# Four-layer graph network: scores of two lanes in one pass of TensorE, leaky ReLU on ScalarE, dot product with an accumulated output

## The chip, the cores and the metric

The kernel runs on the 8 cores of one Trainium2 chip, each with its own share of the batch and no exchange between them. The metric is the device time of the slowest core in microseconds. Five engines of a core matter: TensorE (PE; its weight loads are listed apart as PEld), VectorE (DVE), ScalarE (ACT), GpSimd (POOL) and SyncE (SP), which here only issues transfers.

## The reference

`x` is 64 graphs x 128 nodes x 256 features and `adj` 64 x 128 x 128. Four layers follow each other, each as `x = layernorm(x + layer(x, adj))`. The two that the change touches most are the first two, and of the third one reduction:

```python
# layer 0: attention with a leaky ReLU, then a diffusion of two steps
sj = Xw @ aw[:d, 0];  si = Xw @ aw[d:, 0]          # Xw = X @ Wv + bv
e = leaky_relu(sj[:, None, :] + si[:, :, None] + ab[0], negative_slope=0.2)
alpha = A * exp(e)
transition = alpha / (sum(alpha, -1) + 1e-12)
H = relu(sum over k of (transition^k X) @ Wk[k] + bk[k])
# layer 1: eight heads of 32, tanh in place of a softmax
Xp = X @ Wp + bp                                    # per head h: n x 32
Xc = Xp @ C_h^T
attn = tanh(A * (Xc @ Xp^T))                        # per head: 128 x 128
out = relu(concat over h of attn @ Xp)
# layer 2: w = sum(scores * A, -1) is taken as the dot product of q and A k; softmax over nodes; w * v
# layer 3: three graph convolutions with relu between them
```

## The kernel before

Each core has 8 graphs, in four **lanes** of two graphs (`G = 2`). A lane owns two of the eight banks of PSUM (`t.ps`); features lie on partitions in two chunks of 128 (`C = 2`). Products with weights are made from a high and a low part of each operand (`product`, L348 to L352, three matmuls of one pass each); products between activations are plain fp32 (L451, L473, L491, L515, L525, L626). ScalarE and VectorE bring results out of PSUM: `evacuate` (L857 to L860) writes the high part or a copy, `lo_part` (L1077 to L1080) the low part.

There is no scheduler at run time. For each engine the program lists its steps in one order that was written out (`a_scores(l0, 0)`, `a_x1t(l2)`, ...), and semaphores hold a step until what it needs is there; an engine never passes a waiting instruction. The steps that the change and the prediction speak of, with lines of the profile:

- First layer. `a_y2` (PE) makes the node terms of the attention, `a_si` (L429) spreads one of them over a row of the bank, `a_z` on VectorE adds the other one and a constant (L1161) and takes max(0.2 z, z) (L1166), `a_exp` on ScalarE (L885), `a_alpha` on VectorE (L1173), `a_rsum` and `a_rt` (L436, L444) the row sums and their reciprocals, `a_trans` (L1185), then the two steps of diffusion `a_ty2` (L451) and `a_tz` (L473), with `a_xw1` and `a_xw0` as products of the raw features beside them.
- Layernorm, four times per lane: `a_sum` (L1126), `norm_stats` (L1091), `norm_aggr` (L1098 and L1100; L1098 is a one-element memset, the spacer), `norm_eps` (L1107), a power on GpSimd (L1429), `norm_rows` (L1114).
- Second layer. `a_x1t` turns the rows (L373), `a_xpt` (L350 to L352 with `split1` on the right), `a_xct` (L491), `a_xp` (L499). `a_scores(t, k)` (L515) makes the scores of heads 2k and 2k+1 of each chunk: 8 matmuls with 32 rows of contraction, one row group of the array for each head, into the lane's two banks. `a_scores` on VectorE (L1195), called the mask below, multiplies them by the adjacency; `a_tanh` on ScalarE (L913); `a_xht` (L525), four heads side by side in four column groups; `a_xh` (L535).
- Third layer. `b_x2t`, `b_qkv` (L350 to L352 with 384 columns), `c_ak` (L554), `c_wsum` on VectorE as a product (L1205) and a sum (L1208), `c_wt` (L562), `c_wmin` (L1213), `c_exp` on ScalarE (L927, L929), `c_wnorm`, `c_weigh` (L1226).
- Fourth layer: `c_ax` and `c_h2` (L380), `c_h1`, `c_s2` (L580 to L585), `c_s3`, `c_out` (L626), `c_sum` (L1244), and the stores.

Weights are split once, a section at a time: `split_weights(n)` on ScalarE (L855) and `lo_of_weights(n)` on VectorE (L1075). `has_weights(n)` makes TensorE's next step wait for both.

## Time and profile before

| what | value |
|---|---|
| median of 3 runs | 119.99 us (118.82, 120.09, 119.99) |
| profiled execution, its own time | 118.45 us |
| its span, slowest core | 116.7 us (8 cores: 116.0 to 116.7 us) |
| PE busy | 108.0 us (93%) |
| DVE busy | 83.5 us (72%) |
| ACT busy | 63.0 us (54%) |
| POOL busy | 18.1 us (15%) |
| granted TensorE clock, mean of the slowest core | 0.992 |

The span is from the first to the last instruction of the slowest core; 1.75 us of the profiled execution lie around it. A share of the whole span is a mean over stages: which engine holds the others up has to be read stage by stage, and a busy PE is partly the modelled ends of pipelined matmuls.

### The profile page before, as it was taken

How to read it: one execution, taken by the hardware profiler on the slowest of the kernel's cores; microseconds unless marked ns; L12 is line 12 of the kernel's file. 1: busy time of each engine (PE TensorE's matmuls, PEld its weight loads, DVE VectorE, ACT ScalarE, POOL GpSimd, SP SyncE). 2: the span in 40 equal slices, each digit the busy share in tenths (PEclk: the TensorE clock that was granted, in tenths of full speed). 3: DMA queues.
4: the chain of work that ended last, by engine and by line, in shares of the span. 5: the costliest groups of instructions: out<-in, count | busy, mean ns of one | idle time of the engine just before them, and what ended most of it. 6: DMA issues, size and time to landing. Idle time of an engine off the chain costs nothing.

```text
span 116.7 us, 2478 instructions; the slowest of 8 cores (116.0 to 116.7 us)
## 1 busy us (share of the span) xinstructions
PE 108.0 (93%) x944; PEld 99.7 (85%) x944; DVE 83.5 (72%) x252; ACT 63.0 (54%) x142; POOL 18.1 (15%) x34
## 2 busy tenths in 40 slices
PE   5989999999999999999999999999989999999900
PEld 5989989999999997978987868989979999999700
DVE  0415895068866479944999999988989972479990
ACT  2715640733043557596958377138759687967200
POOL 6000700000302040200022020220130100014260
PEclk9999999999999999999999999999999999999996
DMA  2998999500000000000000000000000000002204
GB/s 73 208 263 249 336 268 191 189 0 3 0 0 6 0 0 8 0 0 6 0 0 0 6 0 0 0 0 6 3 0 0 0 6 0 0 0 87 93 15 164
DMA packets 5462, 6.35 MB, mean 54 GB/s; under 512 B 838, under 2 KB 4166, under 8 KB 5452
## 3 DMA queue, kind: packets, MB, share of 16 engines
q1 hardware_dynamic: 5020, 5.68, 16.8%
q10 hardware_dynamic: 432, 0.53, 2.0%
q8 instruction: 7, 0.11, 0.4%
q14 instruction: 3, 0.02, 0.1%
HBM read 5.16 MB, written 1.05 MB: 53 GB/s over the span
## 4 chain that ended last, share of the span: by engine, by line
PE 45%; DVE 28%; DMA 7%; ACT 5%; POOL 5%; issue 4%; SPq 2%; POOLq 1%; DVEq 0%
DMA w_raw<-in_wraw 7%; PE ps L350 5%; DVE space L1114 5%; PE ps L352 5%; PE ps L351 5%; POOL rs L1429 5%; DVE st L1091 4%; PE ps L380 4%; DVE space L1195 4%; PE ps L515 3%; PE ps L451 3%; PE ps L473 2%; DVE space L1244 2%; DVE space L1226 2%; PE ps L373 2%
## 5 line engine op out<-in xcount | busy, mean ns | idle before, releaser
L1429 POOL TENSOR_TENSOR rs<-ve,neg_half 128x2 f32<-128x2 f32 (+1 forms) x20 | 14.0, 701 | 85.4 <-DVE ve L1107 85.4
L350 PE MATMUL ps<-w_hi,split 128*128 128x256 f32 (+2 forms) x64 | 20.5, 320 | 0.0
L351 PE MATMUL ps<-w_lo,split 128*128 128x256 f32 (+2 forms) x64 | 18.9, 295 | 0.0
L352 PE MATMUL ps<-w_hi,split 128*128 128x256 f32 (+2 forms) x64 | 18.8, 294 | 0.0
L860 ACT ACTIVATE space<-ps 128x512 f32<-128x512 f32 x20 | 11.7, 596 | 11.8 <-PE ps L451 7.7
L1114 DVE TENSOR_SCALAR space<-space,mv,rs 128x256 f32<-128x256 f32 x32 | 11.9, 407 | 2.8 <-POOL rs L1429 2.5
L1091 DVE BATCH_NORM_STATS2 st<-space 128x6 f32<-128x256 f32 x32 | 12.4, 418 | 0.3
L350 PEld LDWEIGHTS ps<-w_hi,split 128*128 128x128 f32 x64 | 12.2, 191 | 0.3 <-issue 0.2
L351 PEld LDWEIGHTS ps<-w_lo,split 128*128 128x128 f32 x64 | 12.1, 190 | 0.2
L352 PEld LDWEIGHTS ps<-w_hi,split 128*128 128x128 f32 x64 | 12.1, 189 | 0.0
L1195 DVE TENSOR_TENSOR space<-ps,space 128x1024 f32<-128x1024 f32 x8 | 9.6, 1217 | 2.9 <-PE ps L515 2.9
L913 ACT ACTIVATE space<-space 128x1024 f32<-128x1024 f32 x8 | 8.4, 1056 | 3.9 <-DVE space L1195 3.8
L1080 DVE TENSOR_TENSOR split<-ps,split 128x512 fp32r<-128x512 f32 x12 | 8.2, 686 | 2.9 <-ACT split L860 2.9
L350 PE MATMUL ps<-split,w_lo 128*128 128x256 f32 x32 | 9.8, 307 | 0.1
L860 ACT ACTIVATE split<-ps 128x512 fp32r<-128x512 f32 x12 | 7.2, 598 | 3.6 <-PE ps L373 2.1
L380 PE MATMUL ps<-space 128*128 128x128 f32 x64 | 8.7, 279 | 0.4 <-ACT space L860 0.3
L352 PE MATMUL ps<-split,w_hi 128*128 128x256 f32 x32 | 9.0, 281 | 0.0
L351 PE MATMUL ps<-split,w_hi 128*128 128x256 f32 x32 | 9.0, 281 | 0.0
L1075 DVE TENSOR_TENSOR w_lo<-w_raw,w_hi 128x512 fp32r<-128x512 f32 (+3 forms) x11 | 6.5, 593 | 3.1 <-ACT w_hi L855 3.1
L515 PEld LDWEIGHTS ps<-space 32*128 32x128 f32 x128 | 7.3, 186 | 1.4 <-issue 0.8
L1238 DVE TENSOR_TENSOR split<-space,split 128x512 fp32r<-128x512 f32 x8 | 5.5, 687 | 4.2 <-ACT split L940 3.4
L515 PE MATMUL ps<-space 32*128 32x128 f32 x128 | 8.5, 283 | 0.0
(95 smaller groups left out, 241.6 us busy)
## 6 DMA issues: line engine op xcount, KB each, us to landing
w_raw<-in_wraw SPq DMA_DIRECT2D x5, 256.0 KB, 7.3
space<-in_x SPq DMA_DIRECT2D x4, 256.0 KB, 6.1
out<-space SPq DMA_DIRECT2D x8, 128.0 KB, 1.9
space<-in_xT SPq DMA_DIRECT2D x3, 256.0 KB, 7.5
space<-in_aT SPq DMA_DIRECT2D x4, 128.0 KB, 7.1
w_raw<-in_wraw SPq DMA_DIRECT2D x1, 384.0 KB, 7.0
wv_cols<-in_wvT ACTq DMA_DIRECT2D x1, 262.5 KB, 6.5
w_raw<-in_wraw ACTq DMA_DIRECT2D x2, 128.0 KB, 3.6
```

The costliest lines, as they stand in the source:

```text
L350: pe.matmul(dst, left[1], right[0], start=start, stop=False, skip_group_check=True)
L351: pe.matmul(dst, left[0], right[1], start=False, stop=False, skip_group_check=True)
L352: return pe.matmul(dst, left[0], right[0], start=False, stop=stop, skip_group_check=True)
L380: mm = pe.matmul(t.quarter(bank, c * G + b), rows[:, b, c * P:(c + 1) * P], t.adj[:, b, :], start=True, stop=True)
L515: mm = pe.matmul(t.quarter(q % 2, c * G + b), t.xp_t[rows_q, c, b, :], t.xc_t[rows_q, c, b, :], start=True, stop=True)
L860: act.activation(dst, t.bank(bank), copy).then_inc(ready, 1)
L913: act.activation(t.attn[:, q], t.attn[:, q], ACT.Tanh).then_inc(attn_ready, 1)
L1080: dve.tensor_tensor(dst, t.bank(bank), hi.bitcast(F32), ALU.subtract).then_inc(ready, 1)
L1091: op = dve.bn_stats(t.st[n][:, b, :], y[:, b, :])
L1114: op = dve.tensor_scalar(dst[:, b, :], y[:, b, :], t.mv[n][:, b, 0:1], t.rs[n][:, b:b + 1], ALU.subtract, ALU.mult)
L1195: dve.tensor_tensor(t.attn[:, 2 * k:2 * k + 2].rearrange("p q c b n -> p (q c) (b n)"), t.ps.rearrange("p q (c m) -> p (q c) m", c=C), adj ...
L1429: pool.tensor_tensor(t.rs[n][:, part], t.ve[n][:, part], neg_half[:, part], ALU.pow)\
```

## The change

Four things change, and with them the order in which every engine's steps are written.

1. The scores of two lanes are issued together. Each call takes the heads 0 and 1 of one lane and 2 and 3 of the other, so that four row groups stand one behind the other, into four banks. Turn 1 takes the other halves. The wait of turn 0 is for lane `u` (1 or 3), that of turn 1 for the masks of both lanes in turn 0.
2. The leaky ReLU of the first layer goes from VectorE (two passes over 128 x 256) to ScalarE: `Prelu` straight from the bank, one call for each graph, with the column term as bias. VectorE now only adds the constant to that column (128 x 2).
3. `c_wsum` makes product and sum in one instruction for each graph, with an accumulated output.
4. The spacer in `norm_aggr` is gone.

```diff
+    def heads(self, turn):
+        first = 2 * (turn ^ (self.n % 2))
+        return range(first, first + 2)
+    def masked(self, turn):
+        return 4 * (self.n // 2) + 2 * turn + self.n % 2 + 1
...
-            def a_scores(t, k):
-                if k == 0:
-                    pe.wait_ge(xct_ready, t.at(1))
-                    pe.wait_ge(xp_ready, t.at(1))
+            def a_scores(t, u, turn):
+                if turn == 0:
+                    pe.wait_ge(xct_ready, u.at(1))
+                    pe.wait_ge(xp_ready, u.at(1))
                 else:
-                    pe.wait_ge(score_ready, t.at(2, 1))
+                    pe.wait_ge(score_ready, u.masked(0))
                 for c in range(C):
                     for b in range(G):
-                        for q in (2 * k, 2 * k + 1):
-                            rows_q = slice(DH * q, DH * q + DH)
-                            mm = pe.matmul(t.quarter(q % 2, c * G + b), t.xp_t[rows_q, c, b, :],
-                                           t.xc_t[rows_q, c, b, :], start=True, stop=True)
+                        for lane in (t, u):
+                            for q in lane.heads(turn):
+                                rows_q = slice(DH * q, DH * q + DH)
+                                mm = pe.matmul(lane.quarter(q % 2, c * G + b), lane.xp_t[rows_q, c, b, :],
+                                               lane.xc_t[rows_q, c, b, :], start=True, stop=True)
                 mm.then_inc(score_mm, 1)
...
+            def a_leaky(t):
+                act.wait_ge(si_mm, t.at(1))
+                act.wait_ge(sj_ready, t.at(1))
+                for b in range(G):
+                    op = act.activation(t.zrelu[:, b, :], t.side[:, 0, b * P:(b + 1) * P], ACT.Prelu,
+                                        bias=t.sj[:, b:b + 1], alpha=SLOPE)
+                op.then_inc(zrelu_ready, 1)
...
-                dve.memset(t.spacer[:, graphs[0]:graphs[0] + 1], 0.0)
...
-            def a_z(t):
-                ...
-                dve.scalar_tensor_tensor(t.zsum, s_i, z_const[:, 0:1],
-                                         t.y2[:, :, D:D + 1].broadcast_to([P, G, P]),
-                                         ALU.add, ALU.add).then_inc(zsum_ready, 1)
-                dve.wait_ge(zsum_ready, t.at(1))
-                dve.scalar_tensor_tensor(t.zrelu, t.zsum, SLOPE, t.zsum, ALU.mult, ALU.max)\
-                   .then_inc(zrelu_ready, 1)
+            def a_sj(t):
+                dve.wait_ge(y2_ready, t.at(1))
+                dve.wait_ge(z_const_ready, 1)
+                dve.tensor_scalar(t.sj[:], t.y2[:, :, D], z_const[:, 0:1], None, ALU.add).then_inc(sj_ready, 1)
...
-                dve.scalar_tensor_tensor(t.qak, t.qk[:, :, 0:E], -E ** -0.5, t.ps[:, :, QKVW:QKVW + E],
-                                         ALU.mult, ALU.mult).then_inc(qak_ready, 1)
-                dve.wait_ge(qak_ready, t.at(1))
-                dve.reduce_sum(t.wsum[:], t.qak, AX_X).then_inc(wsum_ready, 1)
+                for b in range(G):
+                    op = dve.scalar_tensor_tensor(t.qak[:, b, :], t.qk[:, b, 0:E], -E ** -0.5,
+                                                  t.ps[:, b, QKVW:QKVW + E], ALU.mult, ALU.mult,
+                                                  accum_out=t.wsum[:, b:b + 1])
+                op.then_inc(wsum_ready, 1)
```

The order shows three places on which the prediction rests. In these rows `space0` to `space3` are the four lanes' work space, and `split2_1` or `st0_3` carry the lane as their last or first figure.

First, TensorE around the first scores, before (lines L515, L373, L499, L491):

```order
L515 MATMUL ps<-space0 128x128 [waits xp_ready,xct_ready]
L515 MATMUL ps<-space0 128x128 x7
L373 MATMUL ps<-ident,space2 128x128 [waits ln0_out_ready]
L373 MATMUL ps<-ident,space2 128x128 x3
L499 MATMUL ps<-ident,space1 128x128 [waits xpt_ready]
L499 MATMUL ps<-ident,space1 128x128 x3
L491 MATMUL ps<-space1,c_t 128x256 [waits xpt_ready]
L491 MATMUL ps<-space1,c_t 128x256
L515 MATMUL ps<-space0 128x128 [waits score_ready]
L515 MATMUL ps<-space0 128x128 x7
L515 MATMUL ps<-space1 128x128 [waits xp_ready,xct_ready]
L515 MATMUL ps<-space1 128x128 x7
```

and in the changed kernel, the start of the first block of scores (now L523) and what follows it (L480 is lane 3's second step of diffusion, L357 to L359 products with weights):

```order
L458 MATMUL ps<-space3 128x256 [waits trans_ready]
L458 MATMUL ps<-space3 128x256
L523 MATMUL ps<-space0 128x128 [waits xp_ready,xct_ready]
L523 MATMUL ps<-space0 128x128
L523 MATMUL ps<-space1 128x128 x2
...
L380 MATMUL ps<-ident,space2 128x128 [waits ln0_out_ready]
L380 MATMUL ps<-ident,space2 128x128 x3
L472 MATMUL ps<-bias_rows,ones_r 128x512 [waits trans_ready,xa_lo_ready,xa_hi_ready]
...
L480 MATMUL ps<-space3 128x256 [waits zed_ready]
L480 MATMUL ps<-space3 128x256
L523 MATMUL ps<-space0 128x128 [waits score_ready]
```

Lane 0's scores moved from a place of their own to one behind lane 1's `a_xct` and `a_xp`; lane 3's `a_xw0` and `a_tz` moved from before all scores to between the two turns of lanes 0 and 1.

Second, VectorE around the masks of lanes 1 and 2, before (L1195 mask, L1080 low part, L1126 to L1107 lane 0's second layernorm):

```order
L1195 TENSOR_TENSOR space0<-ps,space0 128x1024 [waits score_mm]
L1195 TENSOR_TENSOR space1<-ps,space1 128x1024 [waits score_mm]
L1080 TENSOR_TENSOR split3_1<-ps,split3_1 128x512 [waits x1_hi_ready]
L1195 TENSOR_TENSOR space1<-ps,space1 128x1024 [waits score_mm]
L1195 TENSOR_TENSOR space2<-ps,space2 128x1024 [waits score_mm]
L1075 TENSOR_TENSOR w_lo<-w_raw,w_hi 128x512 [waits w5_hi_ready]
L1126 SCALAR_TENSOR_TENSOR space0<-ps,space0 128x512 [waits xh_mm]
```

and in the changed kernel (mask L1205, low part L1097, L1142 `a_sum`, L1130 `norm_rows`, L1092 low part of weights):

```order
L1205 TENSOR_TENSOR space0<-ps,space0 128x1024 [waits score_mm]
L1123 TENSOR_SCALAR ve0_3<-mv0_3 128x2 [waits ln0_mv_ready]
L1092 TENSOR_TENSOR w_lo<-w_raw,w_hi 128x768 [waits w4_hi_ready]
L1130 TENSOR_SCALAR space3<-space3,mv0_3,rs0_3 128x256 [waits ln0_rs_ready]
L1130 TENSOR_SCALAR space3<-space3,mv0_3,rs0_3 128x256
L1205 TENSOR_TENSOR space1<-ps,space1 128x1024 [waits score_mm]
L1097 TENSOR_TENSOR split3_1<-ps,split3_1 128x512 [waits x1_hi_ready]
L1142 SCALAR_TENSOR_TENSOR space0<-ps,space0 128x512 [waits xh_mm]
...
L1130 TENSOR_SCALAR space0<-space0,mv1_0,rs1_0 128x256 [waits ln1_rs_ready]
L1205 TENSOR_TENSOR space2<-ps,space2 128x1024 [waits score_mm]
L1205 TENSOR_TENSOR space3<-ps,space3 128x1024 [waits score_mm]
```

Lane 2's first mask moved from before lane 0's second layernorm to behind it, and now stands with lane 3's; lane 3's first `norm_rows` moved from before lane 0's second mask to behind that mask and the low part of weight section 4.

Third, TensorE at the first layer's node terms of lane 1, before:

```order
L350 MATMUL ps<-w_hi,split1_0 128x258 [waits xa_lo_ready,xa_hi_ready]
L351 MATMUL ps<-w_lo,split1_0 128x258
L352 MATMUL ps<-w_hi,split1_0 128x258
L350 MATMUL ps<-w_hi,split1_0 128x258
L351 MATMUL ps<-w_lo,split1_0 128x258
L352 MATMUL ps<-w_hi,split1_0 128x258
L429 MATMUL ps<-ident,space0 128x128 [waits y2_ready,w2_lo_ready,w2_hi_ready]
```

and in the changed kernel:

```order
L357 MATMUL ps<-w_hi,split1_0 128x258 [waits xa_hi_ready,xa_lo_ready,w2_lo_ready,w2_hi_ready]
L358 MATMUL ps<-w_lo,split1_0 128x258
L359 MATMUL ps<-w_hi,split1_0 128x258
L357 MATMUL ps<-w_hi,split1_0 128x258
L358 MATMUL ps<-w_lo,split1_0 128x258
L359 MATMUL ps<-w_hi,split1_0 128x258
L436 MATMUL ps<-ident,space0 128x128 [waits y2_ready]
```

The wait for weight section 2 moved six matmuls ahead.

## Rows read from the trace of the kernel before

**Rows 1.** Busy time by stage: stretch, PE, PEld, DVE, ACT, POOL (instructions), clock, DMA.

```profile
42.00:54.20 12.20, 11.77 (x149) 10.09 (x149) 8.18 (x18) 8.94 (x16) 2.02 (x2) 1.00 0.01 2
54.20:93.00 38.80, 37.88 (x375) 34.06 (x372) 36.44 (x111) 24.67 (x63) 4.96 (x8) 1.00 0.00 1
```

**Rows 2.** Groups by line and shape: busy us, mean ns of one | idle before.

```profile
L515 PE MATMUL ps<-space 32*128 32x128 f32 x128 | 8.5, 283 | 0.0
L1195 DVE TENSOR_TENSOR space<-ps,space 128x1024 f32<-128x1024 f32 x8 | 9.6, 1217 | 2.9 <-PE ps L515 2.9
L1161 DVE SCALAR_TENSOR_TENSOR space<-ps,z_const,space 128x256 f32<-128x256 f32 x4 | 1.9, 482 | 4.4 <-PE ps L429 4.3
L1098 DVE MEMSET spacer<- 1x1 f32 x20 | 1.2, 59 | 0.0
L1205 DVE SCALAR_TENSOR_TENSOR space<-space,ps 128x128 f32<-128x128 f32 x4 | 1.1, 282 | 0.0
L1208 DVE TENSOR_REDUCE wsum<-space 128x2 f32<-128x128 f32 x4 | 1.1, 287 | 0.1
L929 ACT ACTIVATE space<-ps,wmin 128x128 f32<-128x128 f32 x8 | 2.8, 359 | 0.0
L929 ACT ACTIVATION_READ_ACCUMULATOR space<-ps,wmin 128x1 f32 x8 | 1.6, 202 | 0.0
```

**Rows 3.** PE in order of time, 56.8 to 59: start, duration, what, count.

```profile
56.85 1.16 PE L515 MATMUL ps<-space 32*128 32x128 f32 x16
57.94 1.08 PE L525 MATMUL ps<-space 128*32 128x128 f32 x32
```

**Rows 4.** PE and DVE at the front, in order of time.

```profile
11.97 0.99 DVE L1075 TENSOR_TENSOR w_lo<-w_raw,w_hi 128x512 fp32r<-128x512 f32 x1 [0.73 <-ACT w_hi L855]
12.62 0.28 PE L350 MATMUL ps<-w_hi,split 128*128 128x258 f32 x1
16.01 0.28 PE L352 MATMUL ps<-w_hi,split 128*128 128x256 f32 x1
16.41 0.61 PE L436 MATMUL ps<-ones,space 128*128 128x1 f32 x4
```

**Rows 5.** PE in order of time, 37 to 44: lengths by start to start.

```profile
37.30 0.39 PE L465 MATMUL ps<-bias_rows,ones_r 128*128 128x512 f32 x1
38.95 0.60 PE L373 MATMUL ps<-ident,space 128*128 128x128 f32 x4
39.38 1.03 PE L473 MATMUL ps<-space 128*128 128x256 f32 x4
43.07 1.16 PE L515 MATMUL ps<-space 32*128 32x128 f32 x16
```

**Rows 6.** Groups that make up lane 3's way: busy us, mean ns of one | idle before.

```profile
L1126 DVE SCALAR_TENSOR_TENSOR space<-ps,space 128x512 f32<-128x512 f32 x8 | 5.5, 682 | 0.5 <-PE ps L473 0.3
L1091 DVE BATCH_NORM_STATS2 st<-space 128x6 f32<-128x256 f32 x32 | 12.4, 418 | 0.3
L1114 DVE TENSOR_SCALAR space<-space,mv,rs 128x256 f32<-128x256 f32 x32 | 11.9, 407 | 2.8 <-POOL rs L1429 2.5
L1080 DVE TENSOR_TENSOR split<-ps,split 128x512 fp32r<-128x512 f32 x12 | 8.2, 686 | 2.9 <-ACT split L860 2.9
L1075 DVE TENSOR_TENSOR w_lo<-w_raw,w_hi 128x768 fp32r<-128x768 f32 x1 | 0.9, 949 | 0.0
L860 ACT ACTIVATE split<-ps 128x512 fp32r<-128x512 f32 x12 | 7.2, 598 | 3.6 <-PE ps L373 2.1 <-PE ps L380 1.3
L1429 POOL TENSOR_TENSOR rs<-ve,neg_half 128x2 f32<-128x2 f32 x12 | 9.3, 778 | 70.1 <-DVE ve L1107 70.1
```

**Rows 7.** DVE in order of time, 54 to 59 [idle before, and its releaser].

```profile
54.21 2.36 DVE L1195 TENSOR_TENSOR space<-ps,space 128x1024 f32<-128x1024 f32 x2 [2.71 <-PE ps L515]
58.95 1.22 DVE L1195 TENSOR_TENSOR space<-ps,space 128x1024 f32<-128x1024 f32 x1
```

**Rows 8.** Whom DVE waited for from 54.2 to 93: us, times, longest.

```profile
DVE space L1114 <- POOL rs L1429: 0.6, 2, 0.3
```

More of the change, by code:

```diff
@@ L107, in __init__ @@
         first.at = late
-        self.zsum = first.take(G, P)
         self.zrelu = first.take(G, P)
@@ L718, in _ @@
-            has_c()
-            a_xw0(l2, 1)
-            has_weights(3)
-            a_tz(l2)
+            has_weights(3)
+            a_xw1(l3, 0)
+            a_xw0(l2, 0)
+            a_xw0(l2, 1)
+            a_xw1(l3, 1)
+            a_x1t(l0)
+            a_tz(l2)
+            a_x1t(l1)
+            a_rsum(l3)
+            a_xpt(l0)
+            a_xpt(l1)
+            a_xct(l0)
+            a_xp(l0)
+            a_rt(l3)
+            a_xct(l1)
+            a_xp(l1)
             a_ty2(l3)
-            a_xpt(l0)
+            a_scores(l0, l1, 0)
@@ L724, in _ @@
+            a_x1t(l2)
             a_xw0(l3, 0)
             a_xw0(l3, 1)
-            a_x1t(l1)
             a_tz(l3)
-            a_xct(l0)
-            a_xp(l0)
-            a_xpt(l1)
-            a_scores(l0, 0)
-            a_x1t(l2)
-            a_xp(l1)
-            a_xct(l1)
-            a_scores(l0, 1)
-            a_scores(l1, 0)
+            a_scores(l0, l1, 1)
+            a_xpt(l2)
+            has_weights(4)
+            a_xct(l2)
             a_x1t(l3)
-            a_xpt(l2)
             a_xht(l0, 0)
@@ L740, in _ @@
             a_xht(l0, 1)
+            a_xpt(l3)
+            a_xh(l0)
             a_xp(l2)
-            a_xct(l2)
-            a_scores(l1, 1)
-            a_scores(l2, 0)
-            a_xh(l0)
-            a_xpt(l3)
-            a_scores(l2, 1)
+            a_xp(l3)
+            a_xct(l3)
+            has_weights(5)
+            a_scores(l2, l3, 0)
             a_xht(l1, 0)
             a_xht(l1, 1)
-            a_xp(l3)
-            a_xct(l3)
+            b_x2t(l0)
             a_xh(l1)
-            b_x2t(l0)
+            a_scores(l2, l3, 1)
@@ L984, in _ @@
-            a_zed(l2)
-            a_x1_hi(l0)
-            a_zed(l3)
+            a_zed(l1)
+            a_y2(l3)
+            a_zed(l2)
+            a_leaky(l3)
+            a_exp(l3)
+            a_x1_hi(l0)
+            split_weights(4)
+            a_x1_hi(l1)
             a_xpt(l0)
-            split_weights(6)
-            a_x1_hi(l1)
+            a_xpt(l1)
             a_xct(l0)
             a_xp(l0)
-            a_xpt(l1)
-            split_weights(5)
+            a_xct(l1)
+            a_xp(l1)
@@ L994, in _ @@
+            a_zed(l3)
             a_x1_hi(l2)
-            a_xp(l1)
-            a_xct(l1)
             a_tanh(l0, 0)
+            a_tanh(l1, 0)
+            a_xpt(l2)
             a_tanh(l0, 1)
             a_x1_hi(l3)
-            a_xpt(l2)
+            a_xct(l2)
             a_xht(l0)
+            a_tanh(l1, 1)
+            a_xpt(l3)
             a_xp(l2)
-            a_xct(l2)
-            a_tanh(l1, 0)
-            a_tanh(l1, 1)
-            a_tanh(l2, 0)
-            a_xpt(l3)
-            a_xht(l1)
@@ L1273, in _ @@
-            a_sum(0, l0)
-            norm_stats(0, l0)
-            norm_aggr(0, l0)
-            a_rrec(l2)
-            norm_eps(0, l0)
-            lo_of_weights(3)
-            a_trans(l2)
-            norm_rows(0, l0)
+            norm_stats(0, l0)
+            lo_of_weights(3)
+            a_rrec(l2)
+            norm_aggr(0, l0)
+            a_sum(0, l1)
+            a_trans(l2)
+            lo_of_weights(6)
+            norm_eps(0, l0)
+            norm_stats(0, l1)
+            norm_rows(0, l0)
```

302 lines of the change are left out of this document (147 added, 155 removed).

## The prediction

> **What bounds the kernel now.** I read the busy time by stage first. It shows two engines near their limit, not one. From 42 to 54 us TensorE is busy for 11.77 of 12.20 us and VectorE for 8.18; from 54.2 to 93 us TensorE has 37.88 of 38.8 us and VectorE 36.44 [rows 1]. So the stage in which most scores are made has VectorE at 94%, and what TensorE saves there counts only as far as VectorE also gets its work sooner. The groups by line come second: the scores (L515) take 8.5 us of TensorE, and the masks that read them (L1195) 9.6 us of VectorE [rows 2]. The change shortens the first and leaves the second as it is. Third, the order of time: VectorE's last long wait for TensorE is 2.71 us and ends at 54.21 us [rows 7]; after it VectorE waits little, 0.6 us for GpSimd's power [rows 8] and 0.2 us for scores (2.9 in all less 2.71) [rows 2, 7]. The end is therefore set by when VectorE begins its closed stretch and by how much work lies in it, up to about 93 us; then by TensorE, whose remaining products are not changed.
>
> **Scores.** Now 16 matmuls of one turn go two abreast: from 56.85 to the next group at 57.94, 1.09 us for 8 steps and the change of shape [rows 3]. That four can go abreast is seen in L525, which uses four column groups: 32 matmuls, 8 steps, 1.08 us [rows 3]. So I price a block of 32 scores at 1.1 us: four blocks are 4.4 us against 8.5 [rows 2], 4.1 us less on TensorE. The other end is no gain, if row groups do not run four abreast: 2.0 us a block.
>
> The Trainium skill, "TensorE: Matmul & The Clock Gate", Part 3 (measured speedup), gives 3.07 for four row tiles in place of 4. By that, an estimate from this page, a block would take about 1.4 us and the gain would be 2.8 us; no run here shows four row groups yet.
>
> **The front.** TensorE now waits for weight section 2 ahead of lane 1's second product. Its low part ends at 11.97 + 0.99 = 12.96 us and the product begins at 12.62 [rows 4]: 0.34 us lost. Against it, the row sums (L436) begin at 16.41, where the matmul before them, at 16.01, lets the next start 0.12 later: a stall of 0.28 us for lane 0's alpha [rows 4]. That stall goes, because the leaky ReLU no longer takes two VectorE passes (0.48 us the first [rows 2], the second no longer) but two ScalarE calls of 128x128 from the bank with a bias, at most 0.36 us each as L929's [rows 2], and the addition to a 128x2 column on VectorE. For the other lanes VectorE stood idle there (4.4 us ahead of L1161 [rows 2]), so up to 3.9 us less of it are worth nothing, and ScalarE's 2.9 us more (8 x 0.36) lie in an engine that from 42 us on is busy for two thirds of the time [rows 1] and before that less; the changed program's order holds one table load, as the one before, so the new function calls for none. I add 0.15 us for lane 0's reciprocal, now behind lane 3's low part. Net +0.2 us; ends -0.3 and +0.6.
>
> **Lane 3's way, the term that decides.** Before lanes 0 and 1 can be scored together, lane 1 must have both its operands, and lane 3's raw product (1.65 us, 37.30 to 38.95) and second diffusion step move behind the first block [rows 5]. The first block starts at about 43.07 - 1.65 - 0.9 for what moves behind it (the step is 1.03 with its tail), + 1.3 for lane 1's `a_xct` and `a_xp` moved ahead (taken as 0.9, like the step, and 0.43, like a turn of rows, 38.95 to 39.38), + 0.2 from the front: 42.0 us, an estimate like all times that follow. The block (1.1), a turn of rows (0.43), the product (1.65) and the step (1.03) put lane 3's result at 46.2 [rows 3, 5]. Two masks (2.36 [rows 7]) are done by 45.7, so the second block is not held up. But VectorE's order now has, one behind the other for lane 3: sum 0.68, statistics 0.84, aggregates some 0.3 (two instructions smaller than a statistic), lane 0's second mask 1.2, the low part of weight section 4 0.95, rows 0.81 [rows 2, 6]: 51.0 us. TensorE stands behind this with lane 2's `a_xct`, which waits for that same weight section, and lane 3's turn of rows; I expect it idle for 1 to 1.5 us there. Then the turn 0.6, ScalarE's high part 0.6, the low part 0.69, `a_xpt` 1.5 (the raw product without its bias), lane 0's `a_xh` 0.6 [rows 5, 6], with 0.05 us at each hand-over: VectorE begins lane 0's second layernorm at 55.3. Sum, statistics, aggregates and section 5's low part bring it to 57.9; it then waits 0.78 us for GpSimd [rows 6], since no mask is left to do in between: the next one needs both lane 2 and lane 3. At 58.65 it has done what the kernel before has done at 58.95 [rows 7], except one mask of 1.18 us. VectorE is 0.9 us behind, although TensorE has less to do. Ends: 0 (every hop here 5% shorter) and 1.9 (a wait of one more step).
>
> The Trainium skill, "TensorEngine Tiling (Array Packing)", section "PSUM Bottleneck", states that tiling speeds up TensorE but not the evacuation of PSUM, which may become the bottleneck. By that rule the 4.1 us are lost up to the masks; the trace agrees, with masks of 9.6 us beside scores of 8.5 [rows 2].
>
> **Inside VectorE's closed stretch.** Spacers: 59 ns each [rows 2]; the 7 ahead of 93 us that nothing hides are worth at most 0.4 us, and could be 0.4 us dearer if the aggregate pays for the wait itself; I take -0.2. The dot product: product 0.28 and sum 0.29 now [rows 2]. After: two products of 128x64, at most 0.28 and by half the width some 0.21, each with a read of the accumulator, whose price on VectorE is not in this trace; 0.06 (a one-element memset) and 0.20 (ScalarE's read) bound it [rows 2]. Per lane 0.54 to 0.96 against 0.57; for four -0.1 to +1.6; I take +0.1, nearest to the memset, since both are VectorE's smallest work. The remaining waits, 0.8 us [rows 2, 7, 8], I take to vanish, as lane 0 now leads and its rows are ready early: -0.8; ends 0 and -0.8.
>
> **Sum.** +0.9 - 0.2 + 0.1 - 0.8 = 0.0 us. The 4.1 us of TensorE turn into waits of TensorE. The profiled execution took 118.45 us, 1.5 us under the median of the runs (119.99) and 0.4 under the lowest; the runs lie in two groups, so I set the forecast on the mean of all four times: **119.3 us**. Its own range is 117.8 to 120.6: the ends above, some of which will offset each other, and the 0.7 us by which either group lies off the mean.
>
> **Rivals.**
> A. TensorE is the bound after all. For it: 37.88 of 38.8 us busy even where VectorE is full [rows 1]. Then the end moves by 4.1 - 0.2 = 3.9 us: 115.4; if the waits at lane 3 eat half, 117.3. It needs lane 2's first mask to begin before about 57 us.
> B. Slower: pairing starves VectorE. Place: VectorE's idle time between lane 3's low part and lane 2's first mask, which I put at 2.1 us ahead of 55.3 and 0.8 ahead of 58.65. If lane 2's mask begins later than 60.5 us (my estimate is 59.4), the 0.8 us of later waits no longer pay it back and the whole delay passes to the end: 1.9 - 0.2 + 0.1 = +1.8 us, 121.1. For it: VectorE has nothing else to do then. Against: lane 0 alone sets the first product of the third layer.
> C. The change doesn't do what it says: row groups run two abreast. Each block is 0.9 us longer; the first of each pair stands on VectorE's way: +1.8 us less the 0.8 of waits, 120.3. Against it: column groups go four abreast [rows 3].
>
> **Chances.** Forecast 0.46, A 0.28, B 0.17, C 0.09. One per cent, about what a measurement of this kernel can tell from no change, is 1.2 us, so under 118.8 is faster. The forecast spreads 0.09 faster, 0.33 same, 0.04 slower; A 0.27 faster and 0.01 same; B 0.14 slower and 0.03 same; C 0.05 slower and 0.04 same. Together 0.36 faster, 0.41 same, 0.23 slower. The range 116.0 to 121.2 us leaves out the best part of A and the worst of B, under 2 in 10.
>
> **What would show it.** Scores: L523's 128 matmuls at about 4.4 us busy, four starting together (C: 8 us or more). Lane 3: a TensorE gap of over 1 us at L498 for lane 2 near 49 to 50 us, and VectorE idle ahead of L1142 near 55 us; without these gaps A is right. Lane 2's first mask at 59.4 us: under 57 speaks for A, over 60.5 for B. VectorE from there to 93 us still 93% busy or more. An accumulator read of VectorE listed beside L1216 gives its price. ScalarE still with one table load. The forecast is wrong if TensorE's idle time between 42 and 70 us stays where it was, which would pass the saved time on to the end.

## The result, and the profile after

The change took 120.3 us in the median of 20 runs, the kernel before 118.83 us in the median of 20 runs beside them: 1.0069 of its time, interval [1.0036, 1.0102]. The medians alone lie further apart (1.5 us), since more of the change's runs fall into the upper of two groups of times. The forecast was no change (119.3 us); it came out 0.7% slower. That 120.3 us still lies inside the forecast's own range of 117.8 to 120.6 is due to the width of the range, not to the working. The profiled execution took 120.75 us, its span 118.9 us.

In what follows a core's span counts as **undisturbed** if it is less than 1.1 us above the kernel's median span, else as **long**; spans of 127 us and more, nearly all from executions with a whole die slower, are left out everywhere, though two cores each in `lane3_early`, `old_tail` and `moves_two_abreast` stay under that mark in such executions and count as long.

```profile
core 0: 116.6 us, clock 0.983
core 1: 116.5 us, clock 0.991
core 2: 118.9 us, clock 0.982
core 3: 117.1 us, clock 0.992
core 4: 116.7 us, clock 0.997
core 5: 116.9 us, clock 0.989
core 6: 118.1 us, clock 0.982
core 7: 116.6 us, clock 0.987
```

These are span and mean granted clock of each core in the profiled execution of the change. Two cores are long; before had none (116.0 to 116.7 us). The mean clock does not single them out: core 0 has 0.983 as well. So there are two questions: why every core is a little longer, and what cores 2 and 6 have.

The stages on an undisturbed core (core 0) that answer [rows 1] (columns as there):

```profile
42.00:54.20 12.20, 10.23 (x139) 8.53 (x133) 9.25 (x15) 7.10 (x11) 1.33 (x1) 1.00 0.01 1
54.20:93.00 38.80, 36.47 (x377) 32.39 (x377) 34.87 (x111) 24.77 (x64) 5.68 (x8) 1.00 0.01 1
```

TensorE, busy for 11.77 and 37.88 us before, has 10.23 and 36.47 us: 3 us more idle in the same stretches. The groups by line that answer [rows 2], same core:

```profile
L523 PE MATMUL ps<-space 32*128 32x128 f32 x128 | 4.7, 282 | 1.0 <-ACT space L864 0.9
L1205 DVE TENSOR_TENSOR space<-ps,space 128x1024 f32<-128x1024 f32 x8 | 9.6, 1216 | 1.3 <-PE ps L523 1.2
L891 ACT ACTIVATE space<-ps,sj 128x128 f32<-128x128 f32 x8 | 2.5, 361 | 1.4 <-PE ps L436 1.1 <-DVE sj L1176 0.3
L869 ACT ACT_TABLE_LOAD x1 | 1.3, 1283 | 2.1 <-issue 2.1
L1216 DVE SCALAR_TENSOR_TENSOR space<-space,ps 128x64 f32<-128x64 f32 x8 | 1.4, 217 | 0.0
L1216 DVE DVE_READ_ACCUMULATOR space<-space,ps 128x1 f32 x8 | 0.7, 84 | 0.0
```

The scores fell from 8.5 to 4.7 us, the masks stayed at 9.6. A Prelu call is 361 ns (0.36 at most was expected), still with one table load. The accumulator read of VectorE is 84 ns, so a lane's dot product is 2 x (217 + 84) = 602 ns against 282 + 287 = 569 before.

Where TensorE now waits, in order of time (core 0, start, duration, what, idle before and its releaser), the second block of scores of lanes 0 and 1 first, to set against [rows 3, 5]:

```profile
45.72 1.17 PE L523 MATMUL ps<-space 32*128 32x128 f32 x32
49.81 1.10 PE L498 MATMUL ps<-space,c_t 128*128 128x256 f32 x4 [1.30 <-DVE w_lo L1092]
53.25 0.36 PE L357 MATMUL ps<-split,w_lo 128*128 128x256 f32 x1 [0.49 <-DVE split L1097]
58.28 1.17 PE L523 MATMUL ps<-space 32*128 32x128 f32 x32 [0.92 <-ACT space L864]
```

and VectorE over the same time, against [rows 7]:

```profile
48.76 0.95 DVE L1092 TENSOR_TENSOR w_lo<-w_raw,w_hi 128x768 fp32r<-128x768 f32 x1
50.29 0.74 DVE L1130 TENSOR_SCALAR space<-space,mv,rs 128x256 f32<-128x256 f32 x2 [0.58 <-POOL rs L1440]
55.38 0.69 DVE L1142 SCALAR_TENSOR_TENSOR space<-ps,space 128x512 f32<-128x512 f32 x1 [2.28 <-PE ps L543]
58.60 0.73 DVE L1130 TENSOR_SCALAR space<-space,mv,rs 128x256 f32<-128x256 f32 x2 [0.81 <-POOL rs L1440]
59.51 2.35 DVE L1205 TENSOR_TENSOR space<-ps,space 128x1024 f32<-128x1024 f32 x2 [0.17 <-PE ps L523]
```

This is lane 3's way as forecast: the gap at L498, VectorE idle ahead of 55.38 (said: 55.3), lane 2's first mask at 59.51 (said: 59.4).

The two long cores differ at the front. Core 2 by stretch (columns as in [rows 1]), and the same stretch on core 0:

```profile
12.20:15.60 3.40, 3.40 (x18) 3.40 (x18) 1.92 (x4) 1.12 (x2) 1.89 (x2) 0.50 0.97 280
12.20:15.60 3.40, 3.40 (x30) 3.36 (x30) 2.28 (x4) 3.05 (x9) 1.61 (x2) 1.00 0.96 302
```

On core 2 the granted clock was 0.50, the lower of its two levels, from 12.2 to 15.6 us: 18 matmuls where core 0 did 30. What TensorE did before that (core 2, then core 0, at `start()`, L648):

```profile
9.14 1.05 PE L648 MATMUL ps<-wv_cols 128*128 128x2 f32 x8 [0.98 <-DMA wv_cols<-in_wvT]
...
8.27 0.95 PE L648 MATMUL ps<-wv_cols 128*128 128x2 f32 x8
```

On core 2 the matmul before had started at 7.88 us and TensorE then waited for a transfer; core 6 likewise (1.09 us from start to start). On core 0 it was 0.12 us.

### The profile page after: what moved, and what is told of

Same layout as the page of the kernel before. It is cut to its first block, busy times and chain, and to the rows that moved or that the text cites. A ratio compares the mean times of both kernels' runs of the same rounds, so it can differ in the third digit from the quotient of the medians.

```text
span 118.9 us, 2472 instructions; the slowest of 8 cores (116.5 to 118.9 us)
## 1 busy us (share of the span) xinstructions
PE 106.8 (90%) x944; PEld 97.7 (82%) x944; DVE 79.2 (67%) x236; ACT 65.4 (55%) x150; POOL 18.1 (15%) x34
## 4 chain that ended last, share of the span: by engine, by line
PE 59%; DVE 23%; DMA 6%; ACT 4%; issue 2%; POOL 2%; ACTq 1%; POOLq 0%; DVEq 0%
PE ps L357 8%; PE ps L359 8%; PE ps L358 8%; DMA wv_cols<-in_wvT 6%; PE ps L387 5%; DVE space L1205 4%; DVE space L1130 4%; DVE st L1108 4%; PE ps L480 3%; PE ps L523 3%; PE ps L458 3%; PE ps L593 2%; PE ps L588 2%; PE ps L589 2%; DVE split L1097 2%
## 5 line engine op out<-in xcount | busy, mean ns | idle before, releaser
L357 PE MATMUL ps<-w_hi,split 128*128 128x256 f32 (+2 forms) x64 | 21.3, 332 | 0.4 <-DVE split L1097 0.3
L358 PE MATMUL ps<-w_lo,split 128*128 128x256 f32 (+2 forms) x64 | 19.6, 306 | 0.0
L359 PE MATMUL ps<-w_hi,split 128*128 128x256 f32 (+2 forms) x64 | 19.6, 306 | 0.0
L357 PEld LDWEIGHTS ps<-w_hi,split 128*128 128x128 f32 x64 | 12.8, 200 | 1.3 <-issue 1.0
L1130 DVE TENSOR_SCALAR space<-space,mv,rs 128x256 f32<-128x256 f32 x32 | 12.0, 407 | 2.8 <-POOL rs L1440 2.7
L358 PEld LDWEIGHTS ps<-w_lo,split 128*128 128x128 f32 x64 | 12.9, 201 | 0.3
L359 PEld LDWEIGHTS ps<-w_hi,split 128*128 128x128 f32 x64 | 12.8, 200 | 0.0
L1205 DVE TENSOR_TENSOR space<-ps,space 128x1024 f32<-128x1024 f32 x8 | 9.6, 1216 | 1.3 <-PE ps L523 1.2
L1097 DVE TENSOR_TENSOR split<-ps,split 128x512 fp32r<-128x512 f32 x12 | 8.2, 687 | 2.8 <-ACT split L864 2.5
L357 PE MATMUL ps<-split,w_lo 128*128 128x256 f32 x32 | 9.5, 297 | 0.5 <-DVE split L1097 0.5
L1092 DVE TENSOR_TENSOR w_lo<-w_raw,w_hi 128x512 fp32r<-128x512 f32 (+3 forms) x11 | 6.1, 561 | 5.5 <-ACT w_hi L859 5.5
L953 ACT ACTIVATE split<-ps,wv_cols 128x256 fp32r<-128x256 f32 x16 | 6.7, 476 | 4.3 <-PE ps L359 2.3
L359 PE MATMUL ps<-split,w_hi 128*128 128x256 f32 x32 | 9.0, 281 | 0.0
L387 PEld LDWEIGHTS ps<-space 128*128 128x128 f32 x64 | 7.9, 191 | 0.7 <-DVE space L1130 0.5
L859 ACT ACTIVATE w_hi<-w_raw 128x512 fp32r<-128x512 f32 (+3 forms) x11 | 5.9, 532 | 4.6 <-DMA w_raw<-in_wraw 4.1
```

What stands on the lines that cost most here:

```text
L357: pe.matmul(dst, left[1], right[0], start=start, stop=False, skip_group_check=True)
L358: pe.matmul(dst, left[0], right[1], start=False, stop=False, skip_group_check=True)
L359: return pe.matmul(dst, left[0], right[0], start=False, stop=stop, skip_group_check=True)
L387: mm = pe.matmul(t.quarter(bank, c * G + b), rows[:, b, c * P:(c + 1) * P], t.adj[:, b, :], start=True, stop=True)
L953: op = act.activation(dst[:, m], t.half(1, m), ACT.Relu, bias=(b1_c, b2_c)[n - 1][:, m:m + 1])
L1097: dve.tensor_tensor(dst, t.bank(bank), hi.bitcast(F32), ALU.subtract).then_inc(ready, 1)
```

## The experiments

Three theories. **W**: what the four abreast saves on TensorE is lost in waiting for lanes 2 and 3. **S**: a steady cost on every core, wherever it lies. **H**: more half-clock stretches, through the new front (H': they follow the wait ahead of `start()`, in either kernel).

For every kernel, from its profiled cores without a half-clock stretch before 100 us, the mean time from the first `a_si` (which takes the jitter of the front out) to three marks: the first `c_s3`, the end of the last `c_out`, and the end of the span; then the mean undisturbed span over all runs (uncertain by 0.02 to 0.05 us) and the long spans. Runs of before beside each kernel had 116.2 every time (116.17 to 116.21). The last column is the time against those runs, each with an interval of 0.003 to 0.007 to either side.

| kernel | c_s3 | c_out | end | undisturbed span | long | time to before |
|---|---|---|---|---|---|---|
| before (`before_again`) | 73.80 | 97.45 | 102.88 | 116.23 | 9 of 96 | 1.0013 |
| the change (`after_again`) | 73.65 | 97.65 | 103.18 | 116.63 | 13 of 92 | 1.0091 |
| `old_front` | 73.66 | 97.65 | 103.19 | 116.57 | 8 of 96 | 1.0027 |
| `two_abreast` | 75.29 | 99.29 | 104.77 | 118.30 | 1 of 48 | 1.0142 |
| `early_wv` | 73.61 | 97.60 | 103.07 | 116.59 | 6 of 96 | 0.9999 |
| `lane3_early` | 72.88 | 96.86 | 102.42 | 115.86 | 12 of 84 | 1.0031 |
| `no_leaky` | 74.06 | 98.04 | 103.51 | 116.98 | 5 of 80 | 1.0065 |
| `old_small` | 73.97 | 97.76 | 103.43 | 116.74 | 11 of 80 | 1.0019 |
| `old_tail` | 73.63 | 97.29 | 102.76 | 116.18 | 5 of 78 | 0.9972 |
| `half_after` | 72.90 | 96.89 | 102.44 | 115.83 | 6 of 80 | 0.9957 |
| `half_before` | 73.02 | 96.66 | 102.07 | 115.36 | 1 of 32 | 0.9896 |
| `all_moves` | 72.79 | 96.44 | 101.80 | 115.04 | 0 of 48 | 0.9869 |
| `moves_one_queue` | 72.83 | 96.48 | 101.94 | 115.23 | 3 of 96 | 0.9919 |
| `moves_two_abreast` | 75.17 | 98.81 | 104.23 | 117.15 | 3 of 94 | 1.0041 |
| `before_early_wv` | 73.91 | 97.55 | 102.92 | 116.05 | 1 of 96 | 0.9982 |

The traces that stand ahead and in the result give these marks: before 73.88, 97.52 and 102.97, the change 73.66, 97.64 and 103.18. The 20 runs of the result have undisturbed spans of 116.88; the runs of before beside them have no spans on record.

**before_again.** No edit.

> The kernel before, unchanged, so that the span of every core is listed for it over as many executions as for the change. Of the change's 160 core spans 25 lie above 117.75 us; the other 135 have the median 116.8. In the profiled execution of the change the long cores are those on which TensorE was granted half its clock from about 11.4 or 12.2 us for 3.4 us. Theory H (the half-clock stretch has become more frequent through the change's front): here at most 10 of 160 spans above 117.75, the others at a median of 116.4, time 118.8. Theory S (the half-clock stretch comes by chance, as often before as after, and the change costs 0.4 to 0.5 us on every core): 20 to 30 of 160 above 117.75, the others at 116.4.

Long: 9 of 96, and 18 of 232 in the runs of before beside it; undisturbed 116.2. By the fixed mark of the expectation, 117.75 us, it is 5 of 96, which is H's side; but before's spans start 0.4 us lower, so that mark asks more of them. The change is longer on undisturbed cores: by 0.40 us in spans (116.63), by 0.30 from the first `a_si` to the end (0.20 against the earlier trace of before). So the steady cost of S is there; its other half, that long spans are as frequent before as after, is not shown, and H stays possible.

**after_again.** No edit.

> The change, unchanged, beside the three that follow and beside runs of before on the same chip. On the chip of the runs so far before's core spans without a half-clock stretch had the mean 116.21 us, the change with the old front 116.57. Theory S (a steady cost on every core): mean 116.6 to 116.8 here. Theory H (the front makes the half-clock stretch more frequent): 12% to 16% of the core spans long, against 8% of before's and of the old front's; if under 10% are long here too, the 25 of 160 of the first runs were chance.

120.28 us, 1.0091 [1.0032, 1.0151]; undisturbed 116.63, the lower end of S. Long 13 of 92, 14%, as H has it; before beside it had 20 of 234.

**old_front.**

```diff
 VectorE:  -lo_of_weights(0, 0) xa_lo(l0, [0]) lo_of_weights(0, 1) xa_lo(l0, [1]) start() lo_of_weights(1, 0)
           -start_bias() lo_of_weights(1, 1) lo_of_weights(1, 2)
           +xa_lo(l0, [0]) lo_of_weights(0, 0) xa_lo(l0, [1]) lo_of_weights(0, 1) lo_of_weights(1, 0) start()
           +lo_of_weights(1, 1) lo_of_weights(1, 2) start_bias()
 ScalarE:  xa_hi(l0, [c]) ahead of split_weights(0, c) again
 TensorE:  has_consts() ahead of has_weights(1), has_weights(2) behind a_y2(l1, 1) again
```

> The change with the front of the program in the order of before on VectorE, ScalarE and TensorE (up to the wait for weight section 2); all else as changed. Theory H: at most 10 of 160 core spans above 117.75 us instead of 25, the median of the others 116.6 (0.2 us back, the y2 products start 0.1 us earlier), time 119.2, ratio to before 1.002 to 1.005. Theory S: 20 to 30 of 160 above, the others still at 116.8, time 120.3, ratio 1.006 to 1.010.

From the first `a_si` on nothing changes (103.19 against 103.18). Long spans 8% as in before, but 8 of 96 by the expectation's mark too, between H's 6 at most and S's 12 at least: pointing to H, not proving it.

**two_abreast.**

```diff
-for c in range(C):
-    for b in range(G):
-        for lane in (t, u):
+for lane in (t, u):
+    for c in range(C):
+        for b in range(G):
             for q in lane.heads(turn):
```

> The change with each block of scores issued lane after lane, so that two row groups stand side by side and not four; the order of all else and every wait as changed. Theory W (what four abreast saves on TensorE has become waiting for VectorE's chains of lanes 2 and 3): the four blocks take 2.1 us each instead of 1.17 us, 3.8 us more of TensorE, and the time rises by under 1.5 us, to 120.5 to 121.8, since TensorE waits some 4 us between 42 and 93 us in the change against 1.3 us before. Rival P (TensorE's sum still sets the end, other waits ate the gain): the time rises by 3 to 4 us, to 123.5 to 124.

120.38 us, 1.0142 [1.0082, 1.0201]: slower than the change by 1.6 us to the end mark (the medians are close because only 1 of 48 spans is long here). A block took, on TensorE,

```profile
42.05 1.72 PE L523 MATMUL ps<-space 32*128 32x128 f32 x32
```

1.72 us for 32 matmuls two abreast, not 2.1; from start to next start the four blocks cost 6.60 us against 4.41. So the row groups do run four abreast, and of 2.2 us 1.6 reach the end. W's bound of 1.5 was a little low; P's 3 to 4 us rested on a wrong block. Some 0.7 of each us of TensorE's work thus still reaches the end: the saving is not simply lost in waiting, as W has it.

**early_wv.**

```diff
-act.dma_start(wv_cols[:], wvT)
+act.dma_start(wv_cols[:, 0:D], wvT[:, 0:D])    # ScalarE's queue
+sp.dma_start(wv_cols[:, D:], wvT[:, D:])       # SP's queue, ahead of section 1
...
-wait_ge(wv_loaded, 16)                         # in each of its users
+wait_ge(wv_loaded, 32)
```

> The change with the transfer of wv_cols in two halves, one on each of the two queues, ahead of the two chunks of weight section 1 on SP's queue, so that start() on TensorE should not wait for it (on the two cores of the profile with the half clock TensorE had stood idle 1.26 and 1.09 us ahead of start(), on the other six 0.12 to 0.84). Theory H': that idle time is what the half-clock stretch follows: no core waits over 0.8 us ahead of start(), at most 5 of 160 core spans above 117.75 us, time 118.9 to 119.3. Rival: the idle time is not its cause: 15 to 30 of 160 above, time 120 to 120.5. If section 1 comes late instead, the first y2 product starts after 10.6 us and the clean spans grow.

On all 8 profiled cores TensorE had 0.12 us ahead of `start()` and no half-clock stretch; median 118.79 us. Long were 6 of 96, where the expectation (5 of 160) had 3 at most, and five of these lie 2.5 to 4.9 us above, another size than the stretches seen. For H', with that remainder unexplained; times of 122.8 and 123.5 us in runs of before and of the change are of the same size.

**lane3_early.**

```diff
 VectorE:  +norm_eps(0, l3)
            a_scores(l0, 1)
           -norm_eps(0, l3) lo_of_weights(4)
            norm_rows(0, l3) a_scores(l1, 1) a_x1_lo(l3)
           +lo_of_weights(4)
 TensorE:  has_weights(4) from ahead of a_xct(l2) to ahead of b_qkv(l0, 0)
```

> The change with two moves that leave every instruction as it is. VectorE: norm_eps of lane 3 goes ahead of the mask of lane 0's second half (1.2 us), and the low part of weight section 4 (0.95 us) behind lane 3's x1_lo, into the 2.28 us in which VectorE then idles; TensorE: the wait for section 4 goes from ahead of lane 2's a_xct to ahead of b_qkv, its first user. Theory W (TensorE's saving of the four-abreast scores is lost in waiting for lanes 2 and 3 between 49 and 59 us, 1.30 + 0.49 + 0.92 us): lane 3's way becomes some 1.5 to 2 us shorter, lane 2's wait 1.30 becomes 0.9 or less, lane 3's 0.92 goes, and the spans fall by 1.0 to 2.0 us, to a mean under 115.8: faster than before. Rival B (VectorE's masks and sums set the pace from 59 us on, so an earlier start only lets TensorE wait later): the spans fall by under 0.4 us.

0.76 us faster than the change to the end mark, and shorter than before in undisturbed spans (115.86); under the 1.0 that W had asked for, over B's 0.4. In time it is no faster than before (119.31 us, 1.0031 [0.999, 1.0073]), with 12 of 84 spans long. TensorE's waits (core 1):

```profile
49.12 1.13 PE L498 MATMUL ps<-space,c_t 128*128 128x256 f32 x4 [0.93 <-ACT space L910]
52.19 0.36 PE L357 MATMUL ps<-split,w_lo 128*128 128x256 f32 x1 [0.50 <-DVE split L1097]
57.19 1.06 PE L523 MATMUL ps<-space 32*128 32x128 f32 x28 [0.89 <-ACT space L864]
```

The wait of 1.30 us became 0.93 with another releaser: ScalarE's `a_xpt` was next behind the weight section. The other two stayed, though W had lane 3's 0.92 go. That is why a wait of 1.3 us was not worth 1.3.

**no_leaky.**

```diff
-ScalarE: a_leaky(t): Prelu from the bank, twice a lane; VectorE: a_sj(t)
+VectorE: a_z(t) as before, ahead of a_alpha(t)
```

> The change with the leaky ReLU of the first layer back on VectorE as before (a sum and a maximum of 128 x 256 each), in place of the two Prelu passes on ScalarE; the row of the sum stands on VectorE at the latest place that its user allows. Theory W: ScalarE's two passes of 0.3 us each for two graphs against VectorE's two do not lie on the way that sets the end, time within 0.2 us of the change. Rival L (the leaky ReLU on ScalarE is what costs): faster than the change by 0.3 us or more. Rival F (it frees VectorE for lanes 2 and 3): slower by 0.5 to 1 us, since VectorE gets back 4 x 0.7 us ahead of the first block of scores.

0.33 us slower than the change to the end mark, between W's 0.2 and F's 0.5: the leaky ReLU on ScalarE is a small gain.

**old_small.**

```diff
+dve.memset(t.spacer[...], 0.0)                      # ahead of bn_aggr
-for b in range(G): scalar_tensor_tensor(..., accum_out=t.wsum[:, b:b + 1])
+scalar_tensor_tensor(t.qak, ...); reduce_sum(t.wsum[:], t.qak)
```

> The change with the spacers back ahead of the statistics' aggregation and with the dot product of the second layer as a product and a reduction again. Predicted for these two edits: spacers -0.2 us, accumulated dot +0.1 us; so by the sum 0.1 us slower than the change, bounds -0.2 to +0.5. Rival: the accumulated dot product costs more (an extra read of the accumulator behind each graph's pass), then this kernel is faster than the change by 0.2 us or more.

0.25 us slower to the end mark, 0.11 in the spans. The two edits together gain a little, as the sum had it.

**old_tail.**

```diff
 TensorE from c_wt(l3), ScalarE from c_exp(l3), VectorE from c_wsum(l3) on: the order of before
```

> The change, but from lane 3's c_wt on TensorE, its c_exp on ScalarE and its c_wsum on VectorE the instructions stand in the order of before. By the traces so far the change begins its first c_s3 0.16 us earlier than before (87.01 against 87.17 us) and still ends its last c_out 0.19 us later and VectorE's last rows 0.43 us later. Theory E (the new order of the last 24 us costs 0.35 to 0.6 us): mean span of the cores without the half-clock stretch 0.3 to 0.6 us under the change's, about 116.1 to 116.3 where before has 116.2. Rival: the end only follows from what comes before, under 0.15 us.

0.42 us off the change, all of it behind `c_s3` (73.63 there against 73.65): theory E. Undisturbed spans 116.18, before's 116.21. VectorE's longest wait for TensorE from 93 us to the end (core 2; us, times, longest), first in the change:

```profile
DVE space L1255 <- PE ps L634: 2.9, 1, 2.9
```

and in `old_tail` (before has the same 0.7 at its L1244):

```profile
DVE space L1255 <- PE ps L634: 0.7, 1, 0.7
```

In the change VectorE has done its low parts when the last outputs come, then has the sums and statistics of lanes 2 and 3 close together. But that wait is not the loss itself: 0.36 of the 0.42 us lie ahead of the end of the last `c_out`, on TensorE. Between the first `c_s3` and that end TensorE stands idle for 0.04 us in either order; the same matmuls take longer from start to next start (`c_ax` and `c_h2` 0.23 us in all, `c_out` 0.19, the high parts of the products 0.13, `c_s3` 0.10; the low parts 0.24 us less).

**half_after and half_before.**

```diff
-dve.tensor_tensor(t.attn[:, q]..., t.ps..., adj, ALU.mult)                  # 1024 columns
+dve.tensor_tensor(t.attn[:, q]...[:, :, 0:P], t.ps...[:, :, 0:P], adj, ...) # 512 columns
...
+pool.memset(t.attn...[:, 2:, 1, :], 0.0)                                    # each lane, GpSimd
+act.wait_ge(filled, t.n + 1)                                                # ahead of the tanh
```

> The change with masks of half the columns (the first graph's scores only; the attention of the second graph is left unmasked and reads zeros that GpSimd writes early on), so that a mask takes some 0.65 us instead of 1.22 and VectorE has 4.6 us less to do, 8 masks in all, while TensorE's work is the same. Theory V (after the pairing VectorE is what TensorE waits for): the second block of lanes 2 and 3 begins about 1.2 us earlier and the spans fall by 1.0 to 2.5 us, to 114.1 to 115.6, more than in the kernel before. Rival P (TensorE bound): under 0.5 us.

> The kernel before with the same halved masks (the second graph's attention left unmasked, zeros instead). Before, the masks of one lane lie beside the scores of another, and TensorE stood idle only 1.4 us in all: theory V: the spans fall by 0.3 to 1.0 us, less than in the change. If they fall by as much as the change's, VectorE bounds both kernels alike and the pairing has not moved the bound.

Their masks, by line, in `half_after`:

```profile
L1207 DVE TENSOR_TENSOR space<-ps,space 128x512 f32<-128x512 f32 x8 | 5.3, 682 | 1.1 <-PE ps L524 1.0
```

and in `half_before`:

```profile
L1197 DVE TENSOR_TENSOR space<-ps,space 128x512 f32<-128x512 f32 x8 | 5.5, 688 | 3.4 <-PE ps L516 3.2
```

Both compute something else for the second graph; only their time is read. 4.3 us less of VectorE are worth 0.74 us in the change, 4.1 us less 0.81 before. In `half_after` the two blocks of scores of lanes 2 and 3 begin 0.4 and 0.5 us earlier (44.57 and 48.06 us from the first `a_si`, against 44.95 and 48.58), not 1.2. Theory V, that VectorE's masks had become what TensorE waits for, falls: they weigh the same in both kernels, and little in each. In the change the order of lane 3's steps weighs as much with VectorE's load unchanged (`lane3_early`, 0.76). In before five of the eight masks lie between 54.2 and 93 us:

```profile
L1195 DVE TENSOR_TENSOR space<-ps,space 128x1024 f32<-128x1024 f32 x5 | 6.0, 1220 | 2.9 <-PE ps L515 2.9
```

Halved they take 5 x 688 ns, some 2.6 us less in that stretch; the first `c_s3` comes 0.78 us earlier, and TensorE is still busy for 37.89 of its 38.8 us (core 0). In `half_before` core 5 shows the half clock in before's own front, behind the same wait:

```profile
8.46 1.05 PE L641 MATMUL ps<-wv_cols 128*128 128x2 f32 x8 [0.98 <-DMA wv_cols<-in_wvT]
```

**all_moves.**

```diff
 lane3_early, and on VectorE norm_eps(1, l0) ahead of lo_of_weights(5)
 TensorE: has_weights(5) from ahead of a_scores(l2, l3, 0) to ahead of c_h1(l0)
 old_front, old_tail, early_wv
```

> The change with all moves together: lane 3's norm_eps ahead of the mask, the low part of weight section 4 behind lane 3's x1_lo, that of section 5 behind lane 0's second norm_eps, TensorE's waits for sections 4 and 5 at their first users; front and end in the order of before; wv_cols in two halves on two queues. Sum of the parts measured so far: 0.77 (lane 3) + 0.4 (end) + 0.1 (front) + 0.1 to 0.3 (section 5's low part, 0.65 us off lane 0's way): the mean span of undisturbed cores falls from 116.6 to 115.0 to 115.3 us, 1 us under before's 116.2, and the time to 117.2 in most runs, since TensorE no longer stands idle ahead of start(). If instead VectorE's closed stretch takes the gain back, the span stays above 115.8.

117.13 us against 118.56 us of before: 0.9869 [0.9815, 0.9923], faster than both kernels. The parts nearly add up: 0.76 + 0.42 = 1.18 of the 1.38 us to the end mark; the other 0.2 fit what was expected of section 5, which no run has by itself.

```profile
span 115.2 us, 2473 instructions; the slowest of 8 cores (114.6 to 115.2 us)
PE 105.0 (91%) x944; PEld 96.7 (84%) x944; DVE 80.6 (70%) x236; ACT 65.9 (57%) x150; POOL 17.5 (15%) x34
```

No core is long in any of its runs.

**moves_two_abreast, moves_one_queue, before_early_wv.** `all_moves` with the edit of `two_abreast`; `all_moves` with one transfer of wv_cols; before with the edit of `early_wv`.

> The kernel with all moves, with the scores issued lane after lane, two row groups abreast. In the change this cost 1.85 us of 2.2 us more TensorE work (c_out at 112.91 against 111.01, both beside a start at equal si within 0.26 us). Theory W: with lane 3's way shortened TensorE waits less, so at least as much of the 2.2 us reaches the end: 1.6 to 2.2 us slower than the kernel with all moves, undisturbed cores at 116.6 to 117.2, above before's 116.2: without the four abreast no version of this order gains. Rival: the moves alone are the gain, then under 1 us, 115.5 to 116.0.

119.36 us, 1.0041 [1.0004, 1.0079] of before. The four abreast is worth 2.4 us to the end mark here (1.6 in the change): with lane 3's way shorter all of TensorE's 2.2 us arrive. Without it the reordered program is 0.4% slower than before.

> The kernel before with wv_cols in two halves on two queues and nothing else. Theory H' (the half-clock stretch follows TensorE's idle time ahead of start(), in either kernel): long core spans fall from 8% of before's to under 2%, the time of nearly all runs is 118.2 to 118.6 us, ratio to before 0.990 to 0.997, while the undisturbed cores stay at 116.2. Then 1.2 of the 1.4 us of the kernel with all moves against before are the moves' own. Rival: the long spans stay at 5% to 10%.

Long: 1 of 96; 118.26 us against 118.63, 0.9982 [0.9949, 1.0015]; the program behind the front unchanged (102.92). The long spans go as H' had it; the ratio does not reach its 0.990 to 0.997 and is within its interval of 1.

> The kernel with all moves, but with wv_cols as one transfer on ScalarE's queue as before. Theory H': long core spans (over 116.1 us) come back in 6% to 15% of the cores, half or more of the runs take 118.2 to 118.8 us, the others 117.1; undisturbed cores at 115.0 to 115.1. Rival (the order of the front alone decides): under 3% long.

117.61 us, 0.9919 [0.9881, 0.9958]. Long: 3 of 96, between the two expectations, and none above 116.9; 3 of the 12 runs took 118.3 to 118.7 us, where H' had half or more; one core of the profile waited 0.90 us ahead of `start()` and kept its clock. This run does not tell H' from its rival; it does show that the moves alone, without the split transfer, beat before.

## Why the prediction was wrong

- **Scores**: right in the block. It takes 1.10 us from start to start, 4.41 in all against 8.19 us by the same count before; so the saving is 3.8 us, not 4.1, as the 8.5 us were busy time to the ends of the matmuls. By the estimate from the Trainium skill, "TensorE: Matmul & The Clock Gate", Part 3, a block would have been about 1.4 us; measured here it is 1.17 to its end, and the measurement decides. Rival C is out.
- **Lane 3's way**: right in place and size (55.38 and 59.51 us, so neither A's mark of 57 nor B's of 60.5 was met). "The 4.1 us of TensorE turn into waits of TensorE": from the first `a_si` to the last `c_out` TensorE's idle time rose from 1.40 to 4.31 us, 2.9 of 3.8 us. The rest, 1.1 us, lies in other steps, which take longer from start to next start (`a_xh` 0.39, `a_tz` 0.31, `c_out` 0.19, and less in several others).
- **Spacers, dot product, leaky ReLU**: small gains, 0.25 us for the first two and 0.33 for the third; the forecast had 0.1, and a net loss of 0.2 for the front with the leaky ReLU in it, whose order alone is worth 0.0 by `old_front`.
- **Later waits**: wrong. "I take to vanish ... -0.8": VectorE still waits 0.9 us from 59.4 to 93 us, by the waits on core 0 (us, times, longest):

```profile
DVE space L1142 <- PE ps L543: 0.4, 1, 0.4
DVE space L1130 <- POOL rs L1440: 0.3, 1, 0.3
DVE space L1205 <- PE ps L523: 0.2, 1, 0.2
```

  The sign beside it held: VectorE was busy for 31.79 of the 33.60 us from 59.4 to 93 us, 95%. It shows that a busy VectorE does not tell what sets the end.
- **The premise under both terms**: "The end is therefore set by when VectorE begins its closed stretch and by how much work lies in it". In `half_before` some 2.6 us less work in that stretch moved the first `c_s3` by 0.78 us and left TensorE as full as it was; in the reordered program 2.2 us more of TensorE's work moved the end by 1.6 us (the change) to 2.4 us (`all_moves`). That is A's mechanism, though the waits at lane 3 and the new order ate its price. So the +0.9 and the -0.8, both counted in VectorE's work, are not what set the end, and that the first `c_s3` comes 0.15 us earlier than before, where the sum had 0.0, is partly luck: gains and misses offset each other.
- **The step that failed**: "then by TensorE, whose remaining products are not changed". The products are not, their order is. From the first `c_s3` to the end the change takes 29.53 us against 29.08, 0.45 us more; with the old order there (`old_tail`) 29.13. The sum had no term for this. It is the steady loss: with the old order of the end the time is 0.9972 [0.9925, 1.0019] of before, no change that can be told.
- **The level**: "I set the forecast on the mean of all four times" took the two groups of times as equally frequent in both kernels and did not ask what they are. The upper group are runs with a long core: 14 of the change's 20 runs were above 119.9 us, each with one, and none of the other 6 has one; of before's 20 beside it 9 were above 119.2. Its cause was readable in no trace of before, since none of those 8 cores had it.

The Trainium skill, "TensorEngine Tiling (Array Packing)", section "PSUM Bottleneck", by which the evacuation of PSUM may become the bottleneck, was taken as the reason why the gain would be lost. The halved masks speak against it here: evacuating less is worth 0.74 us after pairing and 0.81 us before it.

So of the 0.8 us (0.69% of 118.83), about 0.3 to 0.4 is steady: 0.45 more behind the first `c_s3`, by the order there, less the 0.15 by which it begins earlier. The rest fits more runs with a long core. Whether the new front makes those more frequent is open: 24 of 160 and 13 of 92 in the change, 6% to 14% in five kernels with its front and 1 of 48 in a sixth, against 68 of 974 in all runs of before with spans on record and 8 of 96 with the old front. In the profiled executions TensorE stood 0.64 us or more from start to start ahead of `start()` on 17 of 64 cores with the change's front and on 5 of 40 with before's, which points the same way but is no proof. Open too is why the same matmuls start later one after another in the new order of the end.

## What to carry to other kernels

What an engine saves is worth what its next wait leaves of it: look for the second releaser behind the one that the profile names, and shorten the chain of small steps there before, or together with, the saving. A section that a change "only" reorders belongs in the sum with a term and bounds of its own. When a kernel's times fall into two groups, find in the core spans what makes the upper one before forecasting a median.
